# Moving a router's mask and row statistics to ScalarE, and its rank matmuls ahead of the scores, in a fused attention and mixture-of-experts kernel

## The chip, the cores and the metric

The kernel runs on one core of one Trainium2 chip. The metric is the device time of one execution in microseconds (us). Three executions of the kernel before took 770.42, 772.36 and 773.49 us; the median is 772.36 us. One more execution was profiled.

## What is computed

The input is 16 images (3 x 96 x 96) and 16 texts of 128 rows of 128 numbers. The images become 36 patch tokens each, so there are 16 sequences of 164 tokens, 128 wide. Then, cut to what matters here:

```
h = concat([tokenizer(x), txt], axis=1)          # (16, 164, 128)
n = layernorm(h)
Q, K, V = n @ Wq.T + bq, n @ Wk.T + bk, n @ Wv.T + bv   # 8 heads of 16
attn = Q @ K.T / 4
keep the 25 largest of each row (k = int(5 * log(164)) = 25), softmax over these, zero elsewhere
h = h + (attn_w @ V) @ Wo.T + bo
x = layernorm(h)                                 # row mean and variance
probs = softmax(x @ Wr)                          # 64 experts
top 6 of each row, divided by their sum = gate
h = h + x + shared(x) + sum over the chosen experts of swiglu_e(x) * gate_e
```

The second layernorm's row means and variances, the mask of the six chosen experts and each token's rank in its expert's list are what the change touches.

## The kernel before, in words

The kernel is written engine by engine, and every wait on a semaphore is written by hand, so each engine runs its instructions in the order of the text. The names of the engines in the profile are PE (TensorE), DVE (VectorE), ACT (ScalarE), POOL (GpSimd) and SP.

**Attention** goes over 8 pairs of sequences, `body(i, first, last)` on each engine: i = 0, 1, 2 are written out, 3 to 6 are a hardware loop, 7 is written out. A pair has 2 x 8 x 164 score rows, which are 21 tiles of 128 rows in 7 groups of three (`GROUPS`, `GT`). A group g passes through the engines like this:

- PE computes its scores two groups ahead (`score_group(i, g + 2, ...)`), ACT copies them to SBUF (`copy_scores`, L817).
- DVE finds the 25 largest of each row by four rounds of MAX8 and MATCH_REPLACE8 (L1093 to L1132), and nothing else in most groups.
- ACT sums the exponentials of those kept (`sum_kept`, L822 to L828), POOL subtracts (`shifts`, L1003), ACT takes the exponential of all scores (`exp_all`, L838), POOL multiplies by the marks (`probabilities`, L1010).
- PE transposes the result (`prob_transposes`, L555 and L556), ACT copies it (`take_pt`, L847), PE multiplies by V (`attend`, L575).

**The router** is woven in. While pair i is in attention, pair i-1 gets its output projection (g = 3, `take_y` at L799 to L804 writes it to `h_text` and `h2_patch`), row statistics on DVE (g = 4, `router.statistics` L1453 and `router.aggregates` L1459), the reciprocal deviation on POOL (g = 5, `router.deviation` L1343 to L1353), and its normalised rows on ACT (`router.normalize`, L1386). Pair i-2 gets logits (g = 0), its six best and their marks `taken` on DVE (g = 1, `choose`, `pick`), the mask and the running counts on POOL (g = 1, `router.marks`, L1487 to L1499), the ranks on PE (g = 2, `router.rank`, L1446 and L1447, behind the group's scores) and DVE (`ranks`, L1508), the gates on POOL (g = 2, `router.gates`, L1516 to L1519: mask less one, plus the exponentials `ex` that ACT makes at L1415), the places on POOL (g = 3, L1529), and then 18 indirect DMAs that POOL issues one by one (`router.scatter`, L1373), each sending a column of 128 or 72 records to the list of its expert in DRAM. These 18 are spread over the groups by `EARLIER` and `IN_FRONT`.

POOL's order inside a group is `places` (g = 3), `spread` (L987, g = 4 and 6), `deviation` (g = 5), scatters of `IN_FRONT`, `shifts`, scatters of `EARLIER`, `probabilities`, then `marks` or `gates`. ACT's order is `sum_kept`, `take_pt`, `mark_kept`, `exp_all`, `copy_scores`, then what belongs to the group.

**The end of attention**: for the last two pairs the same router steps stand on DVE, at `router.marks(ve, ...)`, `router.gates(ve, ...)` and the statistics of the last pair, and POOL issues the scatters of the last pair at the very end.

**The experts** (from about 472 us of the span): 93 steps of two tiles of 128 rows, each loaded from `dispatch`, put through the expert's three matrices, and scattered to `results` by POOL (L1668). **Combining** sums the six results of each token.

Of the kernel before, what the change touches and what calls it, by code (L numbers as in the profile page):

```python
# [10 lines left out]
ALU = mybir.AluOpType  # L11
# [293 lines left out]
def attention(nc, es, sb, bank, a, out, v):  # L305
# [5 lines left out]
    with ExitStack() as local:  # L311
# [136 lines left out]
        with nc.Block() as block:  # L448
# [37 lines left out]
            def _(pe):  # L486
# [107 lines left out]
                def body(i, first, last):  # L594
                    for g in range(GROUPS):
# [41 lines left out]
                        if g == 2 and has(i, 2):  # L637
                            router.rank(pe, i - 2, b_q)
# [26 lines left out]
                        if g == 5:  # L665
# [3 lines left out]
                            if not first:  # L669
                                pe.wait_ge(y_ready, 2 * i)  # L670
                                pe.sem_inc(marker, 1)
# [72 lines left out]
            def _(act):  # L744
# [105 lines left out]
                def body(i, first, last):  # L850
                    for g in range(GROUPS):
# [116 lines left out]
            def _(po):  # L968
# [44 lines left out]
                def body(i, first, last):  # L1013
                    for g in range(GROUPS):
# [46 lines left out]
                po.wait_ge(router.set0, 11)  # L1061
# [17 lines left out]
            def _(ve):  # L1079
                def body(i, first, last):  # L1080
                    link = Chain(ve, chain)
                    ve.sem_clear(chain)
                    for g in range(GROUPS):
# [22 lines left out]
                        if g == 4 and has(i, 1):  # L1106
                            router.aggregates(ve, i - 1, counted, chain)
# [82 lines left out]
                for t, m in PARTS:  # L1190
                    ve.wait_ge(y_ready, 2 * (PAIRS - 1) + t + 1)
# [76 lines left out]
class Router:  # L1268
# [8 lines left out]
    def __init__(self, nc, sb, sem, v):  # L1277
# [6 lines left out]
        self.stats = sb("stats", [P, 3, 6])  # L1284
        self.mv = sb("mv", [P, 3, 2])
# [38 lines left out]
        self.mask_ready = sem("mask_ready")  # L1324
        self.rows_ready = sem("rows_ready")
# [12 lines left out]
    def constants(self, po):  # L1338
        for t, value in ((self.minus_half, -0.5), (self.minus_one, -1.0), (self.mv, 1.0), (self.logits, SENT), (self.mask, 0.0), (self.ex, 1.0),
                         (self.best, 0.0), (self.xn, 0.0), (self.rec, 0.0), (self.total, 1.0), (self.rows_f, 0.0)):  # L1340
            po.memset(t.ap(), value).then_inc(self.set0, 1)

# [68 lines left out]

    def exponentials(self, act, n):
# [59 lines left out]
    def pick(self, ve, n):  # L1472
        ve.wait_ge(self.filled, n + 1)
        ve.sem_inc(self.marker, 1)
        if not (isinstance(n, int) and n == 0):
            ve.wait_ge(self.marked, 2 * n)
            ve.sem_inc(self.marker, 1)
        for t, m in PARTS:
# [8 lines left out]
    def marks(self, e, n):  # L1487
        carry, mask = self.carry, self.mask
        e.wait_ge(self.taken_ready, 3 * (n + 1))
        e.sem_inc(self.marker, 1)  # L1490
        for lo, hi, m in ((0, 2, P), (2, 3, T2)):
            e.tensor_scalar(mask[0:m, lo:hi, :], self.taken[0:m, lo:hi, 0:NE], MARK, None, ALU.is_equal).then_inc(self.marked, 1)
        e.wait_ge(self.marked, 2 * (n + 1))
# [16 lines left out]
    def gates(self, e, n, rec, sent):  # L1510
# [7 lines left out]
        e.tensor_tensor(rec[:, :, D:D + NE], rec[:, :, D:D + NE], self.ex[:, :, :], ALU.add).then_inc(self.gate_ready, 1)  # L1518
# [499 lines left out]
```

## Time and profile before

| | |
|---|---|
| median of three executions | 772.36 us |
| the profiled execution, its own time | 774.15 us |
| its span, first to last instruction | 772.3 us |
| attention and router | about 26 to 472 us of the span |
| experts and combining | about 472 to 772 us |
| DVE busy over the span | 593.1 us, 77% |
| POOL busy | 510.8 us, 66% |
| ACT busy | 440.9 us, 57% |
| PE busy | 486.0 us, 63% |
| chain that ended last, POOL's share of the span | 23% |

Busy time is the sum of an engine's instructions. POOL's indirect DMAs count as its instructions, and lie about 0.3 us apart. "Chain that ended last" follows back from the last instruction to what released each step. In timelines, a number in brackets is the time the engine sat idle before the row, and who ended it.

### The profile page before, as it was taken

What the parts mean: (1) busy time and instruction counts of PE and PEld (TensorE: products, weight loads), DVE (VectorE), ACT (ScalarE), POOL (GpSimd) and SP (SyncE); (2) the same over time, 40 slices, a digit from 0 to 9 for tenths busy, and PEclk for the clock granted to TensorE, in tenths of its full rate; (3) what the DMA queues carried; (4) which work ended last, traced back from release to release, by engine and by line L of the source; (5) the groups of instructions that cost most, each with busy time, mean ns of one, the idle gap of its engine ahead of it and who ended that gap; (6) DMA issues with size and microseconds to landing.
All of it is one profiled execution on the core that took longest, in us unless ns stands there. A gap on an engine that the chain in (4) does not pass through costs nothing.

```text
span 772.3 us, 16654 instructions
## 1 busy us (share of the span) xinstructions
PE 486.0 (63%) x3100; PEld 395.7 (51%) x3101; DVE 593.1 (77%) x3055; ACT 440.9 (57%) x1464; POOL 510.8 (66%) x644
## 2 busy tenths in 40 slices
PE   4865657648556574675645565777778868777270
PEld 3543546535445453454433344767667757766150
DVE  3899999999999999999995163757667666656187
ACT  2468987777778877777666321545445455545010
POOL 3325344786887868878686773667777777777453
PEclk9988986876578877788775567989989999999776
DMA  8950091010110101101011633345444444443474
GB/s 278 193 89 2 2 382 68 22 46 16 46 35 20 40 18 36 40 16 38 29 42 42 241 105 90 104 118 143 123 133 136 133 123 132 132 127 92 140 231 147
DMA packets 57946, 76.25 MB, mean 99 GB/s; under 512 B 10705, under 2 KB 48146, under 8 KB 57010
## 3 DMA queue, kind: packets, MB, share of 16 engines
q1 hardware_dynamic: 42162, 49.31, 22.9%
q0 software_dynamic: 12096, 24.37, 9.4%
q10 hardware_dynamic: 3648, 2.14, 0.9%
q8 instruction: 12, 0.20, 0.1%
q14 instruction: 28, 0.23, 0.1%
HBM read 43.76 MB, written 32.01 MB: 98 GB/s over the span
## 4 chain that ended last, share of the span: by engine, by line
POOL 23%; issue 19%; PE 14%; DMA 5%; DVE 5%; ACTq 5%; ACT 4%; SPq 1%; DVEq 1%; POOLq 1%
POOL dispatch L1373 12%; ACTq L1640 4%; POOL arena L1010 3%; POOL results L1668 3%; DMA arena<-dispatch 2%; PE b_x L1693 2%; POOL w_d L987 2%; PE b_pt L1703 2%; DVE arena L1935 2%; PE b_scores L1693 2%; DMA results<-arena,dest 2%; ACT arena L1744 2%; PE b_scores L545 1%; DVEq L1640 1%; SPq L1657 1%
## 5 line engine op out<-in xcount | busy, mean ns | idle before, releaser
L1668 POOL DMA_INDIRECT results<-arena,dest x186 | 179.6, 965 | 72.8 <-issue 49.3
L1373 POOL DMA_INDIRECT dispatch<-rec,rows_i x126 | 123.4, 979 | 37.4 <-issue 35.8
L555 PE MATMUL b_pt<-mats,arena 128*82 128x128 f32 x168 | 57.0, 356 | 135.7 <-POOL arena L1010 135.7
L555 PEld LDWEIGHTS b_pt<-mats,arena 128*82 128x82 f32 x168 | 25.3, 151 | 158.9 <-issue 154.1
L1120 DVE MATCH_REPLACE8 arena<-arena 128x164 f32<-128x164 f32 x336 | 101.5, 310 | 0.0
L1010 POOL TENSOR_TENSOR arena<-arena 128x492 f32<-128x492 f32 x56 | 68.9, 1231 | 45.2 <-ACT arena L838 44.5
L1797 DVE SCALAR_TENSOR_TENSOR arena<-arena,before 128x64 f32<-128x64 f32 x186 | 40.6, 227 | 68.7 <-issue 44.3
L1744 ACT ACTIVATE arena<-b_pt,arena 128x128 f32<-128x128 f32 x124 | 38.9, 364 | 87.2 <-PE b_scores L1703 40.8
L1111 DVE MAX8 arena<-arena 128x8 f32<-128x164 f32 x336 | 87.1, 312 | 0.0
L847 ACT ACTIVATE w_d<-b_pt 82x768 f32<-82x768 f32 x56 | 44.8, 800 | 60.6 <-PE b_pt L556 60.6
L1693 PE MATMUL b_scores<-arena 128*128 128x128 f32 x496 | 69.2, 284 | 13.9 <-DVE arena L1781 12.0
L1693 PEld LDWEIGHTS b_scores<-arena 128*128 128x128 f32 x496 | 62.8, 198 | 16.4 <-issue 12.3
L1703 PE MATMUL b_pt<-w_d,arena 128*128 x248 | 45.7, 312 | 31.6 <-ACT arena L1744 15.7
L1781 DVE COPY arena<-w_gu 128x256 f32 x186 | 58.7, 318 | 3.7 <-PE b_x L1693 0.4
L838 ACT ACTIVATE arena<-arena,shift 128x164 f32<-128x164 f32 x168 | 59.7, 419 | 1.4 <-POOL shift L1003 0.9
L556 PE MATMUL b_pt<-mats,arena 128*82 128x128 f32 x168 | 57.4, 357 | 0.0
L1703 PEld LDWEIGHTS b_pt<-w_d,arena 128*128 128x128 f32 x248 | 36.7, 213 | 38.7 <-issue 38.1
L825 ACT ACTIVATE kept<-arena,neg_max 128x25 f32<-128x25 f32 x168 | 51.1, 306 | 1.8
L1132 DVE MATCH_REPLACE8 arena<-arena 128x164 f32<-128x164 f32 x168 | 51.3, 310 | 0.0
L1105 DVE MATCH_REPLACE8 arena<-arena 128x164 f32<-128x164 f32 x168 | 50.8, 310 | 0.0
L1093 DVE MAX8 arena<-arena 128x8 f32<-128x164 f32 x168 | 43.7, 313 | 5.7 <-ACT arena L817 2.8
L1124 DVE MAX8 arena<-arena 128x8 f32<-128x164 f32 x168 | 43.6, 312 | 0.0
(292 smaller groups left out, 1370.5 us busy)
## 6 DMA issues: line engine op xcount, KB each, us to landing
arena<-dispatch SPq DMA_DIRECT2D x186, 96.5 KB
w_gu<-in_w_gu SPq DMA_DIRECT2D x6, 1408.0 KB, 14.3
dispatch<-zeros SPq DMA_DIRECT2D x1, 6176.0 KB, 34.8
arena<-results SPq DMA_DIRECT2D x8, 768.0 KB
w_d<-in_w_d SPq DMA_DIRECT2D x5, 704.0 KB, 7.7
results<-arena,dest POOLq DMA_INDIRECT x186
dispatch<-rec,rows_i POOLq DMA_INDIRECT x126, 2.4
arena<-results SPq DMA_DIRECT2D x8, 216.0 KB
```

The costliest lines, as they stand in the source:

```text
L555: pe.transpose(b_pt[0:HK, 0, t, :], pr[:, 0:HK], ident[:, :])
L556: last = pe.transpose(b_pt[0:HK, 1, t, :], pr[:, HK:L], ident[:, :])
L838: act.activation(e_all[:, slot(g), t, :], scores[:, slot(g), t, :], ACT.Exp, bias=shift[:, slot(g), t:t + 1]).then_inc(ea_ready, 1)
L1010: po.tensor_tensor(e_all[:, slot(g), :, :], e_all[:, slot(g), :, :], work[:, slot(g), :, :], ALU.mult).then_inc(p_ready, 1)
L1111: seen[t] = link(ve.max(top[:, s, t, 8 * rnd:8 * rnd + 8], work[:, s, t, :]))
L1120: seen[t] = link(ve.match_replace(work[:, s, t, :], top[:, s, t, 8 * rnd:8 * rnd + 8], work[:, s, t, :], MARK))
L1373: po.indirect_dma_start(self.dispatch, bass.IndirectOffsetOnAxis(rows[0:m, t, k:k + 1], 0), rec[0:m, t, :], None).then_inc(sent, 16)
L1668: po.indirect_dma_start(results, bass.IndirectOffsetOnAxis(dest[:, j, t:t + 1], 0), y[:, j, t, :], None).then_inc(stored[j], 16)
L1693: last = pe.matmul(b_gu[j % 3][:, half, t, :], w_now[:, j % 3, t, half * D:(half + 1) * D], xT[:, j, t, :], start=True, stop=True)
L1703: last = pe.matmul(b_y[j % 3][:, t, :], hid[:, j, t, :], w_d[:, bass.ds(e[t], 1), :].rearrange("p a n -> p (a n)"), start=True, stop=True)
L1744: act.activation(y[:, j, t, :], b_y[j % 3][:, t, :], ACT.Copy, scale=rec[:, j, t, bass.ds(D + e[t], 1)]).then_inc(y_ready, 1)
L1781: ve.tensor_copy(w_now[:, j % 3, t, :], w_gu[:, bass.ds(e[t], 1), :].rearrange("p a n -> p (a n)")).then_inc(w_ready, 1)
```

## The change

- `take_y` writes its three parts one by one on ACT, each with an accumulated output: the sum of each row goes to `row_sum`. `y_ready` now counts 3 for a pair.
- DVE's `statistics` and `aggregates` go away for all pairs but the last. In their place POOL makes `less_mean` (`router.means`, g = 4, after `spread`), ACT squares the rows less their mean with an accumulated output (`router.squares`, g = 4, three ACTIVATEs after `take_k`), and POOL makes the deviation from the sum of squares (`router.scales`, g = 5, three instructions where `deviation` had four).
- The mask is made by ACT as Relu(taken / MARK) (`router.masks`, g = 1, two ACTIVATEs); POOL keeps the two additions of the counts (`router.carries`).
- The mask less one is written by ACT (`router.unchosen`, g = 2, two ACTIVATEs after `record`); POOL keeps one addition and the copy of the codes (`router.opened`).
- `router.rank` on PE stands ahead of the group's scores instead of behind them.
- For the last pairs, where the router stands on DVE, nothing changes.

```diff
@@ PE
                         if not (first and g < 2):
                             prob_transposes((g - 2) % GROUPS, G - 2)
+                        if g == 2 and has(i, 2):
+                            router.rank(pe, i - 2, b_q)
                         if g + 2 < GROUPS:
                             score_group(i, g + 2, G + 2)
...
-                        if g == 2 and has(i, 2):
-                            router.rank(pe, i - 2, b_q)
@@ ACT
                 def take_y(i):
                     act.wait_ge(y_done, i + 1)
-                    pair = h_text[:, 2 * i:2 * i + 2, :] if isinstance(i, int) else h_text[:, bass.ds(2 * i, 2), :]
-                    act.activation(pair, b_x[:, 0:2 * D].rearrange("p (u d) -> p u d", u=2), ACT.Copy).then_inc(y_ready, 1)
-                    act.activation(h2_patch[:, i, :], b_x[0:2 * NP_, 2 * D:3 * D], ACT.Copy).then_inc(y_ready, 1)
+                    for t, m in PARTS:
+                        act.activation(router.source(i, t), b_x[0:m, t * D:(t + 1) * D], ACT.Copy,
+                                       accum_out=router.row_sum[0:m, t:t + 1]).then_inc(y_ready, 1)
...
+                        if g == 4 and has(i, 1):
+                            router.squares(act, i - 1)
...
                         if g == 1 and has(i, 2):
+                            router.masks(act, i - 2)
                             router.sums(act, i - 2)
...
                             router.record(act, i - 2, router.rec, i - 2)
+                            router.unchosen(act, i - 2, router.rec, i - 2)
@@ POOL
+                        if g == 4 and has(i, 1):
+                            router.means(po, i - 1, y_ready)
                         if g == 5 and has(i, 1):
-                            router.deviation(po, i - 1)
+                            router.scales(po, i - 1)
...
-                            router.marks(po, i - 2)
+                            router.carries(po, i - 2)
...
-                            router.gates(po, i - 2, router.rec, i - 2)
+                            router.opened(po, i - 2, router.rec, i - 2)
@@ DVE
-                        if g == 4 and has(i, 1):
-                            ve.wait_ge(y_ready, 2 * i)
-                            ve.sem_inc(marker, 1)
-                            counted = router.statistics(ve, i - 1, link)
...
-                        if g == 4 and has(i, 1):
-                            router.aggregates(ve, i - 1, counted, chain)
@@ Router
+    def means(self, po, n, y_ready):
+        po.wait_ge(y_ready, 3 * (n + 1))
+        po.sem_inc(self.marker, 1)
+        po.tensor_scalar(self.less_mean[:, :], self.row_sum[:, :], -1.0 / D, None, ALU.mult).then_inc(self.neg_ready, 1)
+
+    def squares(self, act, n):
+        act.wait_ge(self.neg_ready, n + 1)
+        act.sem_inc(self.marker, 1)
+        for t, m in PARTS:
+            act.activation(self.squared[0:m, t, :], self.source(n, t), ACT.Square, bias=self.less_mean[0:m, t:t + 1],
+                           accum_out=self.square_sum[0:m, t:t + 1]).then_inc(self.mv_ready, 1)
+
+    def scales(self, po, n):
+        po.wait_ge(self.mv_ready, 3 * (n + 1))
+        po.sem_inc(self.marker, 1)
+        po.tensor_scalar(self.rstd[:, :], self.square_sum[:, :], 1.0 / D, EPS, ALU.mult, ALU.add).then_inc(self.rstd_ready, 1)
+        po.wait_ge(self.rstd_ready, 2 * n + 1)
+        po.tensor_tensor(self.rstd[:, :], self.rstd[:, :], self.minus_half[:, :], ALU.pow).then_inc(self.rstd_ready, 1)
+        po.wait_ge(self.rstd_ready, 2 * (n + 1))
+        po.tensor_tensor(self.nbias[:, :], self.less_mean[:, :], self.rstd[:, :], ALU.mult).then_inc(self.nb_ready, 1)
...
+    def masks(self, act, n):
+        act.wait_ge(self.taken_ready, 3 * (n + 1))
...
+        for lo, hi, m in ((0, 2, P), (2, 3, T2)):
+            act.activation(self.mask[0:m, lo:hi, :], self.taken[0:m, lo:hi, 0:NE], ACT.Relu, scale=1.0 / MARK).then_inc(self.marked, 1)
+
+    def unchosen(self, act, n, rec, sent):
...
+        for lo, hi, m in ((0, 2, P), (2, 3, T2)):
+            act.activation(rec[0:m, lo:hi, D:D + NE], self.taken[0:m, lo:hi, 0:NE], ACT.Identity, scale=1.0 / MARK,
+                           bias=self.minus_one[0:m, 0:1]).then_inc(self.unchosen_ready, 1)
...
+    def opened(self, e, n, rec, sent):
+        e.wait_ge(self.ex_ready, 3 * (n + 1))
+        e.sem_inc(self.marker, 1)
+        e.wait_ge(self.unchosen_ready, 2 * (n + 1))
...
+        e.tensor_tensor(rec[:, :, D:D + NE], rec[:, :, D:D + NE], self.ex[:, :, :], ALU.add).then_inc(self.gate_ready, 2)
```

How the instructions stand in i = 2, in PE's order, group g = 2: `b_pt` is the bank of transposed probabilities, `b_q` takes the ranks, `b_scores` the scores of group 4, `b_x` what `attend` makes. Before:

```order
L556 MATMUL b_pt<-mats,arena 82x128
L545 MATMUL b_scores<-arena,w_d 128x164 x3
L1446 MATMUL b_q<-carry,ones_sq 128x192
L1447 MATMUL b_q<-mask,tri 128x192
L575 MATMUL b_x<-w_d,arena 32x164 x8
```

And with the change:

```order
L556 MATMUL b_pt<-mats,arena 82x128
L1487 MATMUL b_q<-carry,ones_sq 128x192
L1488 MATMUL b_q<-mask,tri 128x192
L545 MATMUL b_scores<-arena,w_d 128x164 x3
L575 MATMUL b_x<-w_d,arena 32x164 x8
```

The two rank matmuls have changed places with the scores; what stands behind both, `attend`, has not moved.

POOL's order from g = 3 to g = 5 of i = 2: `w_d<-arena,cols` is `spread`, `shift<-neg_max,log_total` is `shifts`, `arena<-arena` is `probabilities`, DMA is a scatter. Before:

```order
L987 TENSOR_TENSOR w_d<-arena,cols 128x1312
L1003 TENSOR_TENSOR shift<-neg_max,log_total 128x3
L1373 DMA dispatch<-rec,rows_i 176128x193 x2
L1010 TENSOR_TENSOR arena<-arena 128x492
L1346 TENSOR_SCALAR rstd<-mv 128x3
L1348 TENSOR_TENSOR rstd<-rstd,minus_half 128x3
L1349 TENSOR_TENSOR nbias<-mv,minus_one 128x3
L1353 TENSOR_TENSOR nbias<-nbias,rstd 128x3
```

And with the change:

```order
L991 TENSOR_TENSOR w_d<-arena,cols 128x1312
L1351 TENSOR_SCALAR less_mean<-row_sum 128x3
L1007 TENSOR_TENSOR shift<-neg_max,log_total 128x3
L1399 DMA dispatch<-rec,rows_i 176128x193 x2
L1014 TENSOR_TENSOR arena<-arena 128x492
L1363 TENSOR_SCALAR rstd<-square_sum 128x3
L1365 TENSOR_TENSOR rstd<-rstd,minus_half 128x3
L1367 TENSOR_TENSOR nbias<-less_mean,rstd 128x3
```

One instruction has come in ahead of `shifts`, and one has gone from the four of the deviation.

ACT's order at the end of g = 4 of i = 2, with the change; before, the row of `neg_max` followed `take_k` (`arena<-b_v,cols`) at once:

```order
L817 ACTIVATE arena<-b_scores 128x492
L778 ACTIVATE arena<-b_v,cols 128x164
L1357 ACTIVATE squared,square_sum<-h_text,less_mean 128x128 x2
L1357 ACTIVATE squared,square_sum<-h_patch,less_mean 72x128
L822 ACTIVATE neg_max<-arena 128x3
```

The three squares stand between `take_k` and the next group's `sum_kept`.

## Rows read from the trace of the kernel before

**Rows 1.** Windows: from:to, length, busy us of each engine (x instructions), PE clock, DMA share, GB/s.

```profile
250.00:300.00 50.00, 30.80 (x195) 24.11 (x195) 47.56 (x275) 38.47 (x136) 39.12 (x54) 0.76 0.10 31
```

**Rows 2.** Chain that ended last, around 170 us: start, us, what.

```profile
170.24 0.69 DVE arena L1124 x3
...
173.42 0.97 POOL dispatch L1373
```

**Rows 3.** Chain that ended last, 278 to 288 us (i = 5, g = 1 and 2).

```profile
281.02 1.64 PE b_scores L545 x6
...
283.94 1.30 PE b_x L575 x16
...
286.35 0.72 ACT ex L1415 x3
```

**Rows 4.** Groups by line, DVE, 29 to 412 us: busy us, mean ns | idle before.

```profile
L1508 DVE MAX8 rows_f<-b_q 128x8 f32<-128x64 f32 (+1 forms) x18 | 2.9, 217 | 6.6 <-PE b_q L1447 6.6
```

**Rows 5.** Timeline of DVE: i = 1, ranks of i = 4 and 5, statistics of i = 5, last pair.

```profile
98.04 0.49 DVE L1453 BATCH_NORM_STATS2 stats<-h_text 128x6 f32<-128x128 f32 x2 [1.02 <-ACT h_patch L804]
...
234.84 0.49 DVE L1508 MAX8 rows_f<-b_q 128x8 f32<-128x64 f32 x3 [1.27 <-PE b_q L1447]
...
284.20 0.49 DVE L1508 MAX8 rows_f<-b_q 128x8 f32<-128x64 f32 x3 [1.31 <-PE b_q L1447]
...
292.58 0.46 DVE L1453 BATCH_NORM_STATS2 stats<-h_text 128x6 f32 x2
...
293.16 0.07 DVE L1105 MATCH_VALUE_LOAD arena<-arena 128x8 f32 x1
...
294.04 0.30 DVE L1459 BATCH_NORM_AGGREGATE mv<-stats 128x2 f32<-128x6 f32 x3
294.26 0.75 DVE L1111 MAX8 arena<-arena 128x8 f32<-128x164 f32 x3
...
410.97 0.48 DVE L1468 MAX8 best<-logits 128x8 f32<-128x64 f32 x3 [4.33 <-ACT logits L1398]
```

**Rows 6.** Timeline of POOL: one row of i = 2, the rest i = 5.

```profile
153.58 0.20 POOL L1003 TENSOR_TENSOR shift<-neg_max,log_total 128x3 f32<-128x3 f32 x1 [0.53 <-ACT log_total L828]
...
279.49 0.90 POOL L1492 TENSOR_SCALAR mask<-taken 128x128 f32<-128x128 f32 x2
...
283.49 1.23 POOL L1010 TENSOR_TENSOR arena<-arena 128x492 f32<-128x492 f32 x1 [1.64 <-ACT arena L838]
287.41 0.70 POOL L1516 TENSOR_SCALAR rec<-mask 128x192 f32<-128x192 f32 x1 [2.68 <-ACT ex L1415]
...
300.50 0.24 POOL L1346 TENSOR_SCALAR rstd<-mv 128x3 f32<-128x3 f32 x1
300.82 0.89 POOL L1348 TENSOR_TENSOR rstd<-rstd,minus_half 128x3 f32<-128x3 f32 x1
...
302.14 0.19 POOL L1353 TENSOR_TENSOR nbias<-nbias,rstd 128x3 f32<-128x3 f32 x1 [0.24 <-POOL nbias L1349]
302.33 0.20 POOL L1003 TENSOR_TENSOR shift<-neg_max,log_total 128x3 f32<-128x3 f32 x1
```

**Rows 7.** Timeline of ACT: one row of i = 2, the rest i = 5.

```profile
151.92 0.21 ACT L822 ACTIVATE neg_max<-arena 128x3 f32<-128x3 f32 x1 [2.05 <-DVE arena L1132]
...
285.26 0.37 ACT L797 ACTIVATE arena<-b_x,cols 128x128 f32<-128x128 f32 x1 [1.17 <-PE b_x L575]
...
286.95 0.52 ACT L1421 ACTIVATE rec<-xn 128x384 f32<-128x384 f32 x1
...
298.72 0.39 ACT L778 ACTIVATE arena<-b_v,cols 128x164 f32<-128x164 f32 x1
...
304.55 0.87 ACT L1386 ACTIVATE xn<-h_text,nbias,rstd 128x128 f32 x2
```

**Rows 8.** Groups by line, ACT, 29 to 412 us: reading an accumulated output.

```profile
L825 ACT ACTIVATION_READ_ACCUMULATOR kept<-arena,neg_max 128x1 f32 x165 | 30.8, 186 | 0.0
```

**Rows 9.** One line, L1010 on POOL, whole span: duration ns min/median/max, first and last start.

```profile
L1010 POOL TENSOR_TENSOR arena<-arena x56: 1219/1230/1244, 35.3 to 425.4; 128x492 f32<-128x492 f32 x56
```

More of the change, by code:

```diff
@@ L669, in body @@
                             if not first:
-                                pe.wait_ge(y_ready, 2 * i)
+                                pe.wait_ge(y_ready, 3 * i)
                                 pe.sem_inc(marker, 1)
@@ L1060, in _ @@
                 po.wait_ge(zeroed, 4)
-                po.wait_ge(router.set0, 11)
+                po.wait_ge(router.set0, 13)
                 tok.normal(po, 0)
@@ L1190, in _ @@
                 for t, m in PARTS:
-                    ve.wait_ge(y_ready, 2 * (PAIRS - 1) + t + 1)
+                    ve.wait_ge(y_ready, 3 * (PAIRS - 1) + t + 1)
                     counted = router.statistics(ve, PAIRS - 1, then, (t, m))
@@ L1284, in __init__ @@
         self.stats = sb("stats", [P, 3, 6])
+        self.row_sum = sb("row_sum", [P, 3])
+        self.less_mean = sb("less_mean", [P, 3])
+        self.square_sum = sb("square_sum", [P, 3])
+        self.squared = sb("squared", [P, 3, D])
         self.mv = sb("mv", [P, 3, 2])
@@ L1324, in __init__ @@
         self.mask_ready = sem("mask_ready")
+        self.unchosen_ready = sem("unchosen_ready")
         self.rows_ready = sem("rows_ready")
@@ L1338, in constants @@
     def constants(self, po):
-        for t, value in ((self.minus_half, -0.5), (self.minus_one, -1.0), (self.mv, 1.0), (self.logits, SENT), (self.mask, 0.0), (self.ex, 1.0),
+        for t, value in ((self.minus_half, -0.5), (self.minus_one, -1.0), (self.mv, 1.0), (self.row_sum, 0.0), (self.square_sum, 0.0), (self.logits, SENT), (self.mask, 0.0), (self.ex, 1.0),
                          (self.best, 0.0), (self.xn, 0.0), (self.rec, 0.0), (self.total, 1.0), (self.rows_f, 0.0)):
             po.memset(t.ap(), value).then_inc(self.set0, 1)
+    def means(self, po, n, y_ready):
[16 more added lines that the diff above has]
+        po.tensor_tensor(self.nbias[:, :], self.less_mean[:, :], self.rstd[:, :], ALU.mult).then_inc(self.nb_ready, 1)
     def deviation(self, po, n):
@@ L1410, in sums @@
         act.activation(self.log_total[:, :], self.total[:, :], ACT.Ln).then_inc(self.log_ready, 1)
+    def masks(self, act, n):
+        act.wait_ge(self.taken_ready, 3 * (n + 1))
+        if not (isinstance(n, int) and n == 0):
+            act.wait_ge(self.carried, 3 * n)
+            act.sem_inc(self.marker, 1)
+        for lo, hi, m in ((0, 2, P), (2, 3, T2)):
+            act.activation(self.mask[0:m, lo:hi, :], self.taken[0:m, lo:hi, 0:NE], ACT.Relu, scale=1.0 / MARK).then_inc(self.marked, 1)
+    def unchosen(self, act, n, rec, sent):
+        if not (isinstance(sent, int) and sent == 0):
+            act.wait_ge(self.sent, 16 * 3 * KE * sent)
+        for lo, hi, m in ((0, 2, P), (2, 3, T2)):
+            act.activation(rec[0:m, lo:hi, D:D + NE], self.taken[0:m, lo:hi, 0:NE], ACT.Identity, scale=1.0 / MARK,
+                           bias=self.minus_one[0:m, 0:1]).then_inc(self.unchosen_ready, 1)
     def exponentials(self, act, n):
@@ L1477, in pick @@
             ve.sem_inc(self.marker, 1)
+            ve.wait_ge(self.unchosen_ready, 2 * min(n, PAIRS - 2) if isinstance(n, int) else 2 * n)
+            ve.sem_inc(self.marker, 1)
         for t, m in PARTS:
@@ L1487, in marks @@
     def marks(self, e, n):
-        carry, mask = self.carry, self.mask
+        mask = self.mask
         e.wait_ge(self.taken_ready, 3 * (n + 1))
@@ L1492, in marks, with carries @@
             e.tensor_scalar(mask[0:m, lo:hi, :], self.taken[0:m, lo:hi, 0:NE], MARK, None, ALU.is_equal).then_inc(self.marked, 1)
+        self.carries(e, n)
+    def carries(self, e, n):
+        carry, mask = self.carry, self.mask
         e.wait_ge(self.marked, 2 * (n + 1))
@@ L1518, in gates @@
         e.tensor_tensor(rec[:, :, D:D + NE], rec[:, :, D:D + NE], self.ex[:, :, :], ALU.add).then_inc(self.gate_ready, 1)
+        e.tensor_copy(rec[:, :, D + NE], self.codes[:, 3 * n:3 * n + 3] if isinstance(n, int)
+                      else self.codes[:, bass.ds(3 * n, 3)]).then_inc(self.gate_ready, 1)
+    def opened(self, e, n, rec, sent):
+        e.wait_ge(self.ex_ready, 3 * (n + 1))
+        e.sem_inc(self.marker, 1)
+        e.wait_ge(self.unchosen_ready, 2 * (n + 1))
+        e.sem_inc(self.marker, 1)
+        if not (isinstance(sent, int) and sent == 0):
+            e.wait_ge(self.sent, 16 * 3 * KE * sent)
+            e.sem_inc(self.marker, 1)
+        e.tensor_tensor(rec[:, :, D:D + NE], rec[:, :, D:D + NE], self.ex[:, :, :], ALU.add).then_inc(self.gate_ready, 2)
         e.tensor_copy(rec[:, :, D + NE], self.codes[:, 3 * n:3 * n + 3] if isinstance(n, int)
```

## The prediction

> **What bounds the kernel now.** I read the windows first. In 50 us of steady attention DVE is busy 47.56 us, 95%, POOL 39.12 and ACT 38.47 [rows 1]. POOL's figure leaves out some 0.3 us between any two of its 18 scatters a pair, so POOL too is nearly full. Occupancy alone does not say which of the two sets the pace; the chain of waits does. It runs over DVE up to 170 us and then crosses to POOL at 173 us [rows 2]. From there to the end of attention it never touches DVE's search again: POOL's scatters, `probabilities` and `spread` follow each other without a wait of weight, except for one stretch per pair. That stretch is in [rows 3]: POOL's `probabilities` of group 0 ends, PE transposes, computes the scores of group 4 (281.02) and, between 282.66 and 283.94, the two rank matmuls, then `attend` (283.94); ACT takes the result and makes `ex` (286.35), and POOL goes on at 287.41 [rows 6]. POOL waits there twice, 1.64 and 2.68 us [rows 6]. Attention's last scatters are POOL's too, and the experts start behind them.
>
> So in the loop POOL, with that PE and ACT stretch, is a ring of some 49.4 us a pair (DVE's ranks start at 234.84 and 284.20 [rows 5]), and DVE is held to it by one wait: the ranks, 1.31 us at 284.20 [rows 5], 6.6 us over attention [rows 4]. Its own need is the difference, about 48.1 us a pair. Before 170 us, with few or no scatters, DVE sets the pace.
>
> **The change part by part.** The sum is made against the profiled execution (774.15 us, a span of 772.3 and 1.85 around it). The median of the runs is 1.79 lower, and I carry the difference over to it.
>
> *Statistics off DVE.* Three BN_STATS take 292.58 to 293.16 and three aggregates 294.04 to 294.26, together 0.58 + 0.22 = 0.80 us a pair, seven pairs [rows 5]. At i = 1 DVE also waited 1.02 us for ACT's `take_y` [rows 5], so 1.82 us go there, on the path: ACT and POOL wait for DVE in that part, ACT up to 2 us at a time. At i = 2 another 0.80 goes, but POOL has its scatters by then, and it waited for DVE's group only 0.53 us [rows 6]; behind that its own queue is late next. I take 0.53. From i = 3 on POOL sets the pace and DVE's 0.80 a pair buys nothing, and at i = 7 it only lengthens DVE's wait of 4.33 us for the logits [rows 5]. **-2.35 us.**
>
> *Ranks ahead of the scores.* DVE's waits of 6.6 us mostly go. For the ring nothing changes: `attend` stands behind both, and 1.64 + 1.28 us is the same in either order [rows 3]. `mask_ready` comes from POOL behind `probabilities`: without the masks the two additions end near 280.2, before PE is done with the transposes at 281.0, so the rank does not wait. The scores of group 4 come 1.3 us later, some 8 us before DVE reads them, and ACT can copy them before it has to take `attend`'s result at 285.26 [rows 7]. **0.**
>
> *The mask from POOL to ACT.* POOL's 0.90 us at 279.49 [rows 6] lies ahead of its wait of 1.64 us, which grows by as much. Gone from POOL's busy time, nothing from the path. ACT pays some 0.4 us behind the copy of scores; `sum_kept` starts that much later, and the shift behind it has over 1 us to spare. **0.**
>
> *Mask less one.* POOL saves the tensor_scalar, 0.70 us and a gap. But it now waits for two more ACTIVATEs that stand behind the record copy, which begins at 286.95 [rows 7]: about 0.4 us of record, then 0.5 to 0.6 us for the two. Bounds: two ACTIVATEs of 128 and 64 columns take no more than twice the 0.37 us of [rows 7] and no less than 0.3. POOL starts 0.9 us later and does 0.78 less. **+0.15 a pair (-0.1 to +0.35).**
>
> *Means and scales.* `means` is one more small POOL instruction on the ring, by its neighbour 0.24 us [rows 6] and a gap: +0.27. `scales` loses the fourth instruction and the wait behind it: the last one can start at about 301.80 instead of 302.14, -0.34 [rows 6]. That holds if the squares are there. ACT begins them about 298.72 + 0.28 = 299.0 [rows 7]. One square of 128 columns with a pointer bias and a read of the accumulator (0.19 us, [rows 8]) costs between 0.37 [rows 7], the read overlapped, and 0.44 + 0.19 = 0.63, an `xn` with two pointers [rows 7] and no overlap. Nearest is the first, the read in the shadow as it is for the kept exponentials, so they end near 300.2; at the upper bound, 300.9. POOL is free for them at 300.50 + 0.27 = 300.77. **-0.07 a pair (up to +0.15).** `take_y` costs ACT 0.5 us more and the squares 1.1 to 1.9; ACT has waits of up to 2 us there [rows 7] and the shift of group 4 is due at 302.33, when its logarithm would be ready near 302.0.
>
> The ring is POOL's for i = 2 to 7, six times +0.08, **+0.5 us**. Sum: -2.35 + 0.45 = **-1.9 us**: 772.25 against the profile, **770.5** against the median of 772.36.
>
> A rule of the Trainium skill bears on whether DVE's freed time helps POOL. First the row: `probabilities` took 1219 to 1244 ns in all 56 executions, the last at 425.4 when DVE was idle [rows 9]. SBUF — State Buffer, Who interferes with whom, states that a VectorE instruction with two SBUF inputs and a GpSimd instruction that reads SBUF exclude each other for a whole instruction. By it POOL would gain wherever such a VectorE instruction goes; the trace shows no such wait on POOL, so by the rule as by the row the sum stays.
>
> **The rivals.** A measurement of this kernel can tell about 0.5% from no change, 3.9 us.
>
> *A: DVE is the bound after all* (busy 95% [rows 1]; its waits are small). Then all its savings count: 7 x 0.80 + 1.02 + 6.6 = 13.2, 759.2 us. Against it: DVE's wait for the ranks is a wait for PE behind POOL, and ACT's starts of `sum_kept` in the loop mostly do not wait for DVE. The Trainium skill has a rule for this side: Perfetto Trace Analysis, Identifying the Most-Contended Engine, takes the engine with the highest occupancy as the bottleneck, to be optimised first. By that rule the result would be A's.
>
> *B: the squares come late, and POOL stands still before `scales`.* POOL is in order; behind `scales` wait group 4's shift, three scatters and its `probabilities`, and the ring is longer by whatever is late, six times over. It decides from 300.77 on. At my upper bound it is 0.15 us a pair, 0.9 us. To be slower by 0.5% (776.3) takes 5.8 us more, 0.97 a pair: squares done at 301.8, 0.93 us each. I put it there, at **776.3 us.** For it: three hand-overs (POOL, ACT, POOL) where there were none but DVE's. Against: no ACTIVATE of this size takes more than 0.5 us.
>
> *C: the ring shortens by POOL's lighter load*: masks 0.90, tensor_scalar 0.70, the fourth instruction 0.18, less 0.24: 1.55 a pair, six pairs, 9.3 us on top of 2.35: **760.7 us.** It would be so if POOL's waits of 1.64 and 2.68 us were shadows of DVE's ranks. Against it: both end with ACT rows that hang on PE, and PE on POOL.
>
> **Chances.** Forecast 0.72, A 0.13, C 0.07, B 0.08. The forecast's own range is 766.5 to 774.5, since six rings at -0.2 to +0.5 each give -1 to +3 and the stretch between 97 and 173 us could give 1 to 2.5 more, if DVE's lead carries further; below 768.5 lies 0.12 of its 0.72. Faster 0.13 + 0.07 + 0.12 = 0.32; slower 0.08; within 0.5% 0.60. The range that holds the result 8 times in 10 reaches down to C and the weaker half of A, and up past B's start: 760.0 to 775.0.
>
> **What would show it.** Right: DVE busy less by some 5.6 us in attention, its waits for the ranks nearly gone, and in their place waits of DVE at L1099 (the first MAX8 of a group) for `probabilities`, or at the logits of the last pairs; PE's transposes of group 0 still 49.4 us apart from i = 3 on; the switch of the chain from DVE to POOL a few us earlier; POOL's wait for `ex` replaced by a longer one for `unchosen`; less than 0.2 us before `scales`. Wrong: a period of 48 us or less (A or C), or a wait of 0.5 us and more before `scales` (B). If attention ends more than 4 us earlier, my ring was not the bound.

## The result, and the profile after

The changed kernel takes 767.77 us (median of 20 executions, 764.83 to 771.17). The kernel before, measured beside it, takes 770.88 us (20 executions, 768.06 to 774.99). The ratio is 0.9958, with a 95% interval of 0.9945 to 0.9970: 3.2 us faster, between 2.3 and 4.2. That is the forecast's case, with its sign, but a larger size than its -1.9 us.

Of the changed kernel's page, busy time of each engine, to be read against the table of before: DVE has lost 5.5 us and POOL 9.5, ACT has gained 13.1.

```profile
PE 492.2 (64%) x3100; PEld 400.9 (52%) x3101; DVE 587.6 (77%) x3013; ACT 454.0 (59%) x1558; POOL 501.3 (65%) x628
```

Groups by line, DVE of the changed kernel, 29 to 412 us (busy us, mean ns | idle before):

```profile
L1099 DVE MAX8 arena<-arena 128x8 f32<-128x164 f32 x165 | 43.0, 314 | 6.1 <-issue 4.1 <-POOL arena L1014 1.4 <-DVE arena L1132 0.6
L1509 DVE MAX8 best<-logits 128x8 f32<-128x64 f32 (+1 forms) x21 | 3.3, 212 | 11.3 <-ACT logits L1424 11.3
L1555 DVE MAX8 rows_f<-b_q 128x8 f32<-128x64 f32 (+1 forms) x18 | 2.9, 218 | 3.0 <-PE b_q L1488 2.9
```

The same group of the kernel before, L1093:

```profile
L1093 DVE MAX8 arena<-arena 128x8 f32<-128x164 f32 x165 | 42.9, 313 | 5.5 <-ACT arena L817 2.8 <-issue 1.7 <-POOL arena L1010 1.1
```

The wait for the ranks went from 6.6 us [rows 4] to 3.0: more than halved, but not "nearly gone" as the prediction had it. The wait for the logits went from 4.3 us, once [rows 5], to 11.3, spread over the pairs. DVE arrives earlier and stands there for ACT. At the first MAX8 of a group it hardly stands longer for `probabilities` than before (1.4 us against 1.1).

The chain of waits of the changed kernel, near the place where it crossed from DVE to POOL at 173 us before [rows 2]. It leaves DVE at 129.41 us, some 40 us earlier rather than a few, and by here it has long been POOL's:

```profile
162.28 1.27 POOL base L1385 x3
163.56 2.04 POOL w_d L991
...
169.98 1.25 POOL arena L1014
...
171.37 0.41 PE b_pt L555
```

Timeline of POOL of the changed kernel, i = 5, which answers to [rows 6]:

```profile
275.57 1.24 POOL L1014 TENSOR_TENSOR arena<-arena 128x492 f32<-128x492 f32 x1
...
280.90 1.23 POOL L1014 TENSOR_TENSOR arena<-arena 128x492 f32<-128x492 f32 x1 [2.92 <-ACT arena L838]
285.75 0.57 POOL L1577 TENSOR_TENSOR rec<-rec,ex 128x192 f32<-128x192 f32 x1 [3.61 <-ACT rec L1450]
...
294.08 0.26 POOL L1351 TENSOR_SCALAR less_mean<-row_sum 128x3 f32<-128x3 f32 x1
...
297.02 1.23 POOL L1014 TENSOR_TENSOR arena<-arena 128x492 f32<-128x492 f32 x1
298.21 0.20 POOL L1363 TENSOR_SCALAR rstd<-square_sum 128x3 f32<-128x3 f32 x1
...
299.66 0.20 POOL L1007 TENSOR_TENSOR shift<-neg_max,log_total 128x3 f32<-128x3 f32 x1
```

POOL's waits of 1.64 and 2.68 us became 2.92 and 3.61: its lighter load is spent standing still. `scales` has no wait ahead of it, since the squares (0.40, 0.40 and 0.39 us) end before `probabilities` does. Timeline of ACT:

```profile
296.57 0.40 ACT L1357 ACTIVATE squared<-h_text,less_mean 128x128 f32 x1
...
297.63 0.20 ACT L1357 ACTIVATION_READ_ACCUMULATOR squared<-h_patch,less_mean 72x1 f32 x1
297.72 0.20 ACT L822 ACTIVATE neg_max<-arena 128x3 f32<-128x3 f32 x1
```

To compare profiles I take the start of POOL's `probabilities` of group 0 in each pair. "Period" below is its mean distance from i = 3 to i = 7. Before: 179.45, 229.30, 278.17, 328.13, 377.08, a period of 49.41 us. After: 177.45, 226.90, 275.57, 325.47, 374.31, a period of 49.22 us.

| change of time, profile to profile | us |
|---|---|
| by the first search of the window (L1093 at 70.79, now 70.42) | -0.37 |
| by `probabilities` of i = 3 | -2.00 |
| by `probabilities` of i = 7 | -2.77 |
| by the last pair's first scatter (450.11, now 447.27) | -2.84 |
| by the end of the span (772.3, now 766.7) | -5.6 |

The last 2.8 us fall in the experts, whose code is the same. From that scatter to the end of the span it is 322.2 us before and 319.4 after, and 318.1 to 321.3 in the twelve experiments. The profile of before was the longest of all there. So its -5.6 us are not to be explained by the change. The attention part, -2.84 + 0.37 = -2.5 us, agrees with the timed -3.2 (2.3 to 4.2).

### The profile page after: what moved, and what is told of

It reads as the page before. It is cut to its first block, busy times and chain, and to the rows that moved or that the text cites. A ratio compares the mean times of both kernels' runs of the same rounds, so it can differ in the third digit from the quotient of the medians.

```text
span 766.7 us, 16690 instructions
## 1 busy us (share of the span) xinstructions
PE 492.2 (64%) x3100; PEld 400.9 (52%) x3101; DVE 587.6 (77%) x3013; ACT 454.0 (59%) x1558; POOL 501.3 (65%) x628
## 3 DMA queue, kind: packets, MB, share of 16 engines
q10 hardware_dynamic: 3648, 2.14, 1.0%
## 4 chain that ended last, share of the span: by engine, by line
POOL 24%; issue 21%; PE 15%; ACT 7%; DVE 6%; DMA 5%; ACTq 3%; DVEq 2%; SPq 1%; POOLq 1%
POOL dispatch L1399 11%; POOL results L1727 5%; POOL arena L1014 4%; ACTq L1699 3%; DMA results<-arena,dest 2%; DVE arena L1994 2%; PE b_pt L1762 2%; DMA arena<-dispatch 2%; PE b_x L1752 2%; ACT arena L1803 1%; POOL w_d L991 1%; PE b_scores L545 1%; DVEq L1699 1%; PE b_pt L555 1%; PE b_scores L1752 1%
## 5 line engine op out<-in xcount | busy, mean ns | idle before, releaser
L555 PE MATMUL b_pt<-mats,arena 128*82 128x128 f32 x168 | 58.2, 361 | 124.9 <-POOL arena L1014 124.8
L1014 POOL TENSOR_TENSOR arena<-arena 128x492 f32<-128x492 f32 x56 | 68.9, 1231 | 48.9 <-ACT arena L838 48.2
L1752 PEld LDWEIGHTS b_scores<-arena 128*128 128x128 f32 x496 | 63.7, 201 | 16.6 <-issue 13.1
L556 PE MATMUL b_pt<-mats,arena 128*82 128x128 f32 x168 | 58.6, 362 | 0.0
## 6 DMA issues: line engine op xcount, KB each, us to landing
w_gu<-in_w_gu SPq DMA_DIRECT2D x6, 1408.0 KB, 13.1
```

The costliest lines, as they stand in the source:

```text
L555: pe.transpose(b_pt[0:HK, 0, t, :], pr[:, 0:HK], ident[:, :])
L556: last = pe.transpose(b_pt[0:HK, 1, t, :], pr[:, HK:L], ident[:, :])
L1014: po.tensor_tensor(e_all[:, slot(g), :, :], e_all[:, slot(g), :, :], work[:, slot(g), :, :], ALU.mult).then_inc(p_ready, 1)
L1752: last = pe.matmul(b_gu[j % 3][:, half, t, :], w_now[:, j % 3, t, half * D:(half + 1) * D], xT[:, j, t, :], start=True, stop=True)
```

## The experiments

Ratios are to the kernel before, measured beside each run. Medians are of 7 to 12 executions, but of 4 for e7 and 5 for e9. Periods, and all times of single instructions, come from one profiled execution of each kernel.

| run | median us | ratio (95% interval) | period us |
|---|---|---|---|
| e1 statistics only | 767.43 | 0.9949 (0.9926 to 0.9971) | 49.07 |
| e2 ranks ahead only | 777.60 | 1.0067 (1.0044 to 1.0091) | 50.74 |
| e3 masks only | 770.60 | 0.9992 (0.9970 to 1.0014) | 49.18 |
| e4 changed, DVE load | 772.59 | 0.9992 (0.9969 to 1.0016) | 49.00 |
| e5 masks and ranks | 772.45 | 1.0020 (1.0000 to 1.0041) | 49.49 |
| e6 before, ring reordered | 768.36 | 0.9959 (0.9935 to 0.9983) | 48.98 |
| e7 changed, ring reordered | 765.89 | 0.9915 (0.9893 to 0.9936) | 49.22 |
| e8 e7, DVE load | 768.70 | 0.9969 (0.9949 to 0.9988) | 49.07 |
| e9 changed, idle place used | 764.80 | 0.9907 (0.9874 to 0.9939) | 48.64 |
| e10 e9, DVE load | 769.93 | 0.9978 (0.9955 to 1.0000) | 48.68 |
| e11 before, idle place used | 779.20 | 1.0086 (1.0062 to 1.0109) | 51.03 |
| e12 e1, idle place used | 775.90 | 1.0051 (1.0025 to 1.0077) | 50.76 |

### The parts of the change alone

e1 takes the hunks on `take_y`, `means`, `squares`, `scales` and DVE's statistics, and leaves the rest as before.

> The kernel before with the statistics part alone (accumulated outputs of take_y, means and scales on POOL, squares on ACT). My theory (POOL's ring sets the pace from i = 3 on): all of the gain falls at i = 1 and 2, about -1.9 us there; period of the ring (PE's transposes of group 0, i = 3 to 7) 49.3 us, between 49.1 and 49.5, against 49.41 before; total -2.3 us, ratio 0.997. Rival A (DVE is the bound): period 48.6, total -6.6 us, ratio 0.991. If this part alone gives the whole 3.2 us of the change, the rest of the change is worth nothing.

Measured: 0.9949, a larger gain than the expected 0.997, and short of A's 0.991. This part alone is worth as much as the whole change. The period fell by 0.34 us to 49.07, just below the expected 49.1, and far from A's 48.6.

e2 is one move on PE:

```diff
+                        if g == 2 and has(i, 2):
+                            router.rank(pe, i - 2, b_q)
                         if g + 2 < GROUPS:
                             score_group(i, g + 2, G + 2)
```

> The kernel before with the ranks ahead of the scores on PE and nothing else. My theory: DVE's waits for the ranks fall from 6.6 us to under 3 and come back as waits elsewhere; period 49.4 us, total 0, ratio 1.000 (0.999 to 1.001). Rival A: DVE gets its waits back as time, -4 to -6.6 us, ratio 0.992 to 0.995.

Measured: neither. It is slower, 1.0067, with 1.3 us more a pair. Timeline of PE in e2, i = 5:

```profile
284.34 0.42 PE L556 MATMUL b_pt<-mats,arena 128*82 128x128 f32 x1
285.25 0.98 PE L1446 MATMUL b_q<-carry,ones_sq 128*128 128x192 f32 x2 [0.49 <-POOL carry L1499]
286.02 0.85 PE L1447 MATMUL b_q<-mask,tri 128*128 128x192 f32 x2
286.66 1.85 PE L545 MATMUL b_scores<-arena,w_d 128*128 128x164 f32 x6
```

With the masks on POOL, the carry comes late and PE stands still in front of the scores and of `attend`. That costs 0.83 us at i = 5 (the distance from `probabilities` of group 1 to that of group 2), and 1.87 us at i = 4 and 6. The windows over the ring stretch (from:to, length, PE busy us, granted clock, DMA share, GB/s) tell why. Before, i = 4 to 7:

```profile
230.60:237.60 7.00, 6.20 (x45) 0.76 0.00 0
279.47:286.47 7.00, 6.92 (x43) 0.59 0.00 0
329.43:336.43 7.00, 6.29 (x46) 0.76 0.00 0
378.38:385.38 7.00, 6.92 (x43) 0.59 0.01 4
```

And in e2, the same four:

```profile
232.40:239.40 7.00, 6.42 (x37) 0.54 0.00 0
283.20:290.20 7.00, 6.42 (x36) 0.52 0.00 0
334.15:341.15 7.00, 6.34 (x35) 0.51 0.00 0
384.97:391.97 7.00, 6.05 (x35) 0.54 0.01 2
```

Before, the clock rises to the upper level ahead of `attend` in every second pair, and in e2 in none of the four. The 1.04 us that i = 4 and 6 lost on top of the 0.83 (1.87 - 0.83) go with that, and are as large as the difference between the short and the long pairs before. DVE also stood 7.1 us in the loop for `take_y` at its BN_STATS, which it did not before.

e3 takes `masks` and `unchosen` on ACT and `carries` and `opened` on POOL, nothing else.

> The kernel before with the mask and the mask less one on ACT (POOL less 1.6 us a pair) and nothing else. My theory: POOL only waits longer; +0.15 us a pair, period 49.55 us, total +0.9 us, ratio 1.001. Rival C (the ring shortens by POOL's lighter load): -1.6 us a pair, period 47.8 us or DVE's own 48.1, total -8 to -9 us, ratio 0.989.

Measured: 0.9992, period 49.18, 0.23 us less than before where C needs 1.6. POOL's load is not the ring's, and C falls. My +0.15 is not there in the loop. At i = 7 it is, and larger: from `probabilities` of group 1 to that of group 2 it is 10.79 us before and 11.27 in e3, where POOL waits 3.96 us for `unchosen`.

e5 is e3 with the move of e2 on top.

> The kernel before with the masks on ACT and the ranks ahead of the scores, no change to the statistics. Theory now (ranks ahead of the scores cost time only where PE must wait for the carry that stands behind POOL's masks, and where that wait also keeps PE's clock low during the ring stretch): with the masks gone from POOL, PE waits for no carry, the clock is high again in every second ring stretch, and the period is back at 49.2 us (49.0 to 49.5) against 50.74 with the ranks alone; ratio 0.998 to 1.002. Rival: the order of ranks and scores costs by itself, through the later copy of the scores and DVE's wait for take_y (10.5 us with the ranks alone); then the period stays above 50.2 us and the ratio above 1.004.

Measured: period 49.49, ratio 1.0020. The rival falls: with the masks gone from POOL, the ranks ahead cost 0.19 us a pair (e5 against e3, from `probabilities` of group 1 to that of group 2, i = 4 to 6), where by the same distances e2 lost 1.53. But DVE's wait for `take_y` in the loop (6.5 us) is there without any harm to the period. So it was never the cause.

### Does DVE's load count?

e4 is the changed kernel with its statistics computed on DVE as well, where nothing reads them:

```diff
+                        if g == 4 and has(i, 1):
+                            ve.wait_ge(y_ready, 3 * i)
+                            ve.sem_inc(marker, 1)
+                            counted = router.statistics(ve, i - 1, link)
...
+                        if g == 4 and has(i, 1):
+                            router.spare_aggregates(ve, i - 1, counted, chain)
```

> The changed kernel with the three BN_STATS and three aggregates put back on DVE (0.80 us a pair), where nobody reads their result. My theory: they cost what they saved at i = 1 and 2 (1.5 to 2.3 us) and nothing behind; period 49.2 us as in the changed kernel, DVE's waits for the logits shorter by as much; ratio against the kernel before 0.998. Rival A: +0.8 us a pair in the loop too, period 50.0 us, total +6.6 us on the changed kernel, ratio 1.004.

Measured: the period is not longer (49.00 against 49.22), and the ratio rises by 0.0034, 2.6 us. The load costs time, and in the profile none of it in the loop: `probabilities` of i = 3 starts 2.42 us later than in the changed kernel, that of i = 7 only 1.57 us later. The slack can be seen. Between 178 and 376 us, four pairs, DVE of e4 still waits 3.9 us for POOL's `probabilities` and 4.1 us for `take_y`. A, which needs 0.8 us in every pair and a ratio of 1.004, falls.

### Shortening the ring

e6 and e7 are the kernel before and the changed one with this edit (`unchosen` only in e7); e8 is e7 with the load of e4.

```diff
-EARLIER = {3: (0, 2), 4: (2, 4), 5: (4, 7), 6: (8, 10), 0: (10, 13), 1: (15, 18)}
-IN_FRONT = {6: (7, 8), 1: (13, 15)}
+EARLIER = {4: (2, 4), 5: (4, 7), 6: (8, 10), 0: (10, 13), 1: (15, 18)}
+IN_FRONT = {3: (0, 2), 6: (7, 8), 1: (13, 15)}
@@ ACT
+                        if g == 2 and has(i, 2):
+                            router.exponentials(act, i - 2)
+                            router.record(act, i - 2, router.rec, i - 2)
+                            router.unchosen(act, i - 2, router.rec, i - 2)
                         if g + 2 < GROUPS:
                             copy_scores(i, g + 2, G + 2)
```

> The kernel before with a shorter ring: ACT makes ex and the record ahead of the copy of group 4's scores instead of behind take_v, and POOL issues the first two scatters ahead of group 2's shift, where it stood still for 2.7 us. Theory (POOL's ring bounds the loop): the ring loses 1.5 to 2 us a pair, DVE's own 48.1 us is the next bound, period 48.1 us (47.9 to 48.5), -6 to -8 us in all, ratio 0.991 (0.989 to 0.993). Rival A (DVE is the bound already): no gain, ratio 0.999 to 1.001, period 49.4.

> The changed kernel with the same shorter ring. Theory: with the ring out of the way DVE's 0.80 us a pair now counts in the loop: period 47.3 us (47.0 to 47.8), attention ends some 10 us earlier than in the changed kernel, ratio 0.982 (0.979 to 0.986) against the kernel before. Rival: if the ring was not the bound, 0.996 as for the change itself.

> The shorter ring on the changed kernel, with the 0.80 us of unused statistics a pair put back on DVE. Theory: DVE is the bound here, so each pair costs 0.8 us more than in the run before, period 48.1 us, +4 to +5 us against it, ratio 0.988. Rival (DVE still has slack with the short ring): no more than 0.2 us a pair, ratio as in the run before.

Measured: 0.9959, 0.9915 and 0.9969. The totals of e6 and e7 lie between theory and rival. The periods are far from the theory's 48.1, 47.3 and 48.1: 48.98, 49.22 and 49.07. POOL no longer waits long for `ex` (0.69 us in e7). In e7's chain of waits, though, the stretch from 228.7 to 236.7 us at i = 4 is now ACT's queue, without a gap:

```profile
230.01 0.97 ACT arena L838 x3
...
231.60 0.51 ACT rec L1461
232.11 0.53 ACT rec L1449 x2
...
233.00 0.35 ACT arena L797
...
234.20 1.01 ACT kept L825 x6
```

Between `probabilities` of groups 0 and 2 the ring is now ACT's, and I had moved ACT's work within that stretch, not out of it. The stretch did get shorter all the same: from `probabilities` of group 1 to that of group 2 it is 8.14 us in e7, against 8.98 in the changed kernel (means of i = 4 to 6). The next distance, from group 2 to group 3, took it back: 7.29 us against 6.46. Timeline of ACT and then of POOL in e7, i = 5:

```profile
287.44 1.08 ACT L838 ACTIVATE arena<-arena,shift 128x164 f32<-128x164 f32 x3 [1.40 <-POOL shift L1006]
```

```profile
288.60 1.23 POOL L1013 TENSOR_TENSOR arena<-arena 128x492 f32<-128x492 f32 x1 [1.19 <-ACT arena L838]
290.62 2.38 POOL L990 TENSOR_TENSOR w_d<-arena,cols 128x1312 f32<-128x1312 f32 x1 [0.79 <-ACT arena L771]
```

With the two scatters ahead of the shift, `exp_all` starts late. Behind it in ACT's order stand `take_y` and the copy at L771 that `spread` reads, so `spread`, which never waited in the loop of the kernel before or of the changed one, now waits 0.8 us in every pair (0.5 in e6). The pair i = 7 has no `spread`, and there the gain stays: 10.96 us from group 1 to group 2 in the changed kernel, 9.25 in e7, with 7.91 and 7.92 behind it. That is 1.71 of the 2.44 us by which the first scatter of the last pair comes earlier in e7 (444.83) than in the changed kernel (447.27). DVE's 0.80 us a pair again left the period alone (e8), where DVE waits 4.4 us for `take_y` in the loop. Yet e8's median is 2.8 us above e7's; its profiled execution, the fastest of its ten, shows little of that, and I did not locate it.

e9 puts the three in ACT's idle 1.57 us ahead of `take_pt` (with the same scatters in front). e10 adds the load of e4, e11 does it to the kernel before, e12 to e1.

```diff
+                        if g == 2 and has(i, 2):
+                            router.unchosen(act, i - 2, router.rec, i - 2)
+                            router.record(act, i - 2, router.rec, i - 2)
+                            router.exponentials(act, i - 2)
                         if not (first and g < 2):
                             take_pt(i if g >= 2 else i - 1, (g - 2) % GROUPS, G - 2)
```

> The changed kernel with the mask less one, the record and ex made by ACT in its idle 1.57 us ahead of take_pt of g = 2, and the first two scatters ahead of group 2's shift. Theory now: between prob(0) and prob(2) the ring runs over ACT's queue, and only work taken out of that queue shortens it; the last reorder left it there. Now 1.66 us of ACT's work leave it: period 47.8 us (47.3 to 48.4) against 49.22 in the changed kernel, -6 to -8 us on it, ratio 0.987 against the kernel before. Rival: something else holds the loop at 49.2 us (POOL alone or DVE's waits); then the period stays and the ratio is 0.992 to 0.996.

> The same with the 0.80 us of unused statistics a pair back on DVE. Theory: DVE needs 47.3 us a pair in the run before and 48.1 here, so now it is the bound or close to it: period +0.3 to +0.8 us against the run before. Rival (DVE is not the bound even at a ring of 47.8 us): period within 0.1 us of the run before.

> The kernel before with record and ex in the same idle place and the two scatters in front. Theory: ACT's queue between prob(0) and prob(2) loses 1.1 us; period 48.2 us (48.0 to 48.6), DVE's own need of 48.1 us next, ratio 0.991 (0.988 to 0.993). Rival: period stays at 48.98 us as with the last reorder, ratio 0.996.

> The statistics part alone with the same reorder, masks on POOL and ranks behind the scores. Theory: POOL's 1.6 us of masks lie beside ACT's queue and cost nothing, and ACT has 0.9 us less to do, so this is as fast as the changed kernel with the reorder or faster: period 47.6 us (47.2 to 48.2), ratio 0.985. Rival (POOL's masks are on the ring): period above 48.6 us.

Measured: e9 has the shortest loop, 48.64 us, and the lowest ratio, 0.9907. The interval of the changed kernel (0.9945 to 0.9970) lies just above its own; that of e7 (0.9893 to 0.9936) overlaps it. I had expected 47.8. From group 1 to group 2 it is 7.41 us, 1.6 us less than in the changed kernel. The two scatters in front took half of that back, since group 2's shift stands behind them, `exp_all` behind the shift, and the copy for `spread` behind `exp_all`: from group 2 to group 3 it is 7.29 us, as in e7. Timeline of POOL in e9, i = 5:

```profile
285.88 0.97 POOL L1398 DMA_INDIRECT dispatch<-rec,rows_i  x1 [0.30 <-issue]
286.88 0.20 POOL L1006 TENSOR_TENSOR shift<-neg_max,log_total 128x3 f32<-128x3 f32 x1
288.27 1.23 POOL L1013 TENSOR_TENSOR arena<-arena 128x492 f32<-128x492 f32 x1 [1.19 <-ACT arena L838]
```

e10 has the period of e9, 48.68: DVE, whose need with the load is 48.1, still is not the bound, and waits 3.6 us for `take_y` in the loop. The medians of e9 and e10 are 5.1 us apart all the same. In the two profiles, `probabilities` of i = 3 starts 3.08 us later in e10. Of this 2.14 us come between groups 1 and 3 of i = 2. PE's output projection takes 5.34 us there, in e9 3.03, and `spread` waits for what follows it (0.73 us in e9):

```profile
147.56 2.38 POOL L990 TENSOR_TENSOR w_d<-arena,cols 128x1312 f32<-128x1312 f32 x1 [2.87 <-ACT arena L771]
```

The rest of the 5.1 us I did not locate.

e11 and e12 went the other way, by 1.6 us a pair and more. ACT in e11, i = 5:

```profile
288.95 0.35 ACT L1414 ACTIVATE ex<-logits,shift_six 128x64 f32<-128x64 f32 x1 [1.81 <-POOL shift_six L1484]
```

`shift_six` stands on POOL behind the masks. With these on POOL, ACT waits 1.81 us for it, and everything of the ring behind `ex` with it. With these on ACT (e9) it does not wait. So the masks, worth nothing in e3, are what lets the ring be shortened in e9. Both expectations on e11 missed; on e12 the rival's period, above 48.6, came about.

## Why the prediction was right, and which of its steps were not

**The bound.** Right. Three times 0.80 us a pair were put on DVE (e4, e8, e10), and the period moved by -0.22, -0.15 and +0.04 us. Each period is that of one profile; the waits that DVE still had in each (8.0, 4.4 and 3.6 us in four pairs) say the same. The Trainium skill (Perfetto Trace Analysis, Identifying the Most-Contended Engine) takes the engine with the highest occupancy as the bottleneck. With DVE as the bottleneck A's 759.2 us should have come out; here the engine at 95% had slack. The ring was named less well: of its stretch between `probabilities` of groups 0 and 2, ACT's queue is as much a part as PE and POOL (e7).

**Statistics at i = 1, -1.82 us.** Right, as a mean. From DVE's L1093 at 70.79 to that at 117.73 it was 46.94 us, and 45.05 after: -1.89. Its two parts are not equally firm. The 0.77 us of work is always there. The wait for `take_y` was 1.02 us before [rows 5], and in the nine profiles that have statistics on DVE it runs from 0 (e3, e6, e8, e10) to 3.38 us. Group of DVE rows of e2:

```profile
99.23 0.49 DVE L1453 BATCH_NORM_STATS2 stats<-h_text 128x6 f32<-128x128 f32 x2 [3.38 <-ACT h_patch L804]
```

and of e3, in the same place:

```profile
95.69 0.47 DVE L1471 BATCH_NORM_STATS2 stats<-h_text 128x6 f32<-128x128 f32 x2
```

The mean of the nine is 1.06.

**Statistics at i = 2, -0.53 us.** Not seen in the changed kernel. DVE's lead grew to 2.66 us by L1093 at 165.39 (now 162.36, less the start's 0.37), but POOL's at i = 3 was only 2.00 - 0.37 = 1.63 us, where the step said 2.35. In e1, with the same statistics, it was 2.5. The difference came at i = 2, and it goes with TensorE's clock. PE's output projection there, in the changed kernel (timeline of PE, first and last of its nine rows, then POOL's `spread`, which needs what follows it):

```profile
136.21 0.63 PE L585 MATMUL b_x<-mats,arena 128*128 128x128 f32 x2
...
140.85 0.70 PE L592 MATMUL b_x<-rows,ones 1*72 1x128 f32 x2
141.48 1.46 PE L498 MATMUL b_q<-arena,mats 128*128 128x328 f32 x2
...
143.69 2.38 POOL L991 TENSOR_TENSOR w_d<-arena,cols 128x1312 f32<-128x1312 f32 x1 [0.83 <-ACT arena L771]
```

And in e1:

```profile
137.43 0.58 PE L585 MATMUL b_x<-mats,arena 128*128 128x128 f32 x2
...
140.22 0.43 PE L592 MATMUL b_x<-rows,ones 1*72 1x128 f32 x2
140.58 0.82 PE L498 MATMUL b_q<-arena,mats 128*128 128x328 f32 x2
...
142.67 2.38 POOL L989 TENSOR_TENSOR w_d<-arena,cols 128x1312 f32<-128x1312 f32 x1
```

PE starts 1.2 us earlier in the changed kernel and ends 0.9 us later. Its granted clock from 137 to 142 us is 0.50, in e1 0.92. `spread` then starts 1.02 us later than in e1. That is where the rest of DVE's lead stayed. The edits on masks and ranks do not bring that clock about by themselves. The projection takes 5.34 us in five of the fourteen profiles: the changed kernel, e4, e10, e11 and e12, of which the last two have neither edit. It takes 3.0 to 3.8 us in the others, e7 and e9 with both edits among them. What decides it stays open, so the -0.53 us is neither confirmed nor refuted by the changed kernel's one profile.

**The ring, +0.08 a pair.** Wrong in sign: -0.12 a pair for i = 4 to 6. The terms, by the distances of POOL's `probabilities`, means of i = 4 to 6, one profile of each kernel:

| term | forecast | measured | from |
|---|---|---|---|
| ranks ahead of the scores | 0 | +0.19 | e5 against e3 |
| mask and mask less one | +0.15 | -0.01, and -0.13 before `scales` | e3 |
| means | +0.27 | +0.27 | e1 |
| scales | -0.34 | -0.42 | e1 |

The step "+0.15 a pair" for the mask less one failed: in the loop the masks alone lengthen nothing, and at i = 7 they cost 0.48 us (e3). The step "0" for the ranks failed by as much the other way. Their sum in the changed kernel, +0.16, was the forecast's by accident. The -0.13 lies between the start of `probabilities` and that of the next instruction (1.32 us before, 1.19 in e3 and after, 1.31 in e1). Nothing but the code around it differs, and I have no cause for it. The first ring (i = 3) was 0.40 us shorter.

**Ranks: "for the ring nothing changes".** Nearly right (+0.19 a pair), and only on its own condition, that the carry ends before the transposes do. e2 takes that condition away, and the period grows by 1.3 us.

**Sum.** -1.63 at i = 3, -0.8 in the rings: -2.5 us where -1.9 was forecast. B falls: `scales` never waits in the loop, 0.99 us once at i = 1. The range of 760.0 to 775.0 us held the result with 7 us to spare on either side. Its lower part was for A and C, which the runs exclude; its upper end lies below the 776.3 us at which the prediction put B.

**SBUF rule.** The rule of the Trainium skill that the prediction names (SBUF — State Buffer, Who interferes with whom) is about VectorE instructions with two SBUF inputs. The rows of those that left DVE have one tile as input each (`stats<-h_text`, `mv<-stats`), so it promised POOL nothing. `probabilities` took 1230 ns in the median as before [rows 9], between 1222 and 1244: there was no gain.

## What to carry to other kernels

An engine that is 95% busy may have slack: look at what its waits hang on, then put its load back where nobody reads the result and see whether the period moves. Moving an instruction ahead on an in-order engine costs the lateness of its input for all that stands behind it, so a move that costs 0.19 us a pair with its partner edit cost 1.5 us without it. And when a stretch of a ring has become shorter and the ring has not, look at the next stretch for a wait that was not there before: here `spread` gave back the 0.8 us that had been won.

## What the runs showed of the hardware

The ring's length alternates with TensorE's clock. Before, i = 4 and 6 took 48.9 us and i = 3 and 5 took 49.9, with the same instructions. In the stretch of 7 us behind `probabilities` of group 0 the granted clock is 0.76 in the short pairs and 0.59 in the long ones. `attend` of i = 4 ran at the upper of the two levels (2.4 GHz) and that of i = 5 at the lower (1.2 GHz):

```profile
234.51 0.76 PE L575 MATMUL b_x<-w_d,arena 82*32 82x164 f32 x16
```

```profile
283.87 1.32 PE L575 MATMUL b_x<-w_d,arena 82*32 82x164 f32 x16
```

In both, PE had worked without a gap since the transposes; ahead of these it had stood idle 2.71 us at i = 4 and 3.18 us at i = 5. In e2 it stood still for another 0.49 to 0.87 us behind them, and the level rose in none of the four stretches of i = 4 to 7 in time for `attend` (1.29 to 1.32 us). In e5, where that wait is gone, the granted clock is 0.76, 0.59, 0.76 and 0.59 again. I had not reckoned with an idle half microsecond on PE costing a whole one behind it. That it does so is read from one profile of each, and not without exception: at i = 3 of e2, behind a wait of 0.48 us, `attend` took 0.90 us.

The clock counts only where PE is on the ring. In e7 `attend` takes 1.32 us at i = 4 and 0.76 at i = 5, and yet from `probabilities` of group 1 to that of group 2 it is 8.14 us in both, since ACT's queue is the longer way.
